# Where the second gate projection and the second half of the query projection stand in a linear-attention layer

## What was changed

TensorE's second half of the query projection moves from in front of `accumulate(4)` to in front of `accumulate(7)`. Both tiles of the second gate projection move from around `accumulate(7)` to behind the attention's products, where two `keep_clock` products are dropped. The splits of the query half on ScalarE and VectorE move behind those of `kv(7)`.

```diff
@@ TensorE
             accumulate(3)
             front(FCC + 3)
             kv(5)
-            q_projection(1)
             accumulate(4)
             pe.wait_ge(S["f_lo"], FCC + 4)
             kv(6)
             accumulate(5)
             kv(7)
             accumulate(6)
-            pe.wait_ge(S["u_added"], UB + 4)
-            u_projection(1, 0)
+            q_projection(1)
             accumulate(7)
-            u_projection(1, 1)
             pe.wait_ge(S["c_qlo"], 2)
             pe.wait_ge(S["c_sthi"], 1)
             attend_hi(0)
...
             attend_lo(0)
             attend_hi(1)
             attend_lo(1)
-            keep_clock(2, O0)
+            pe.wait_ge(S["u_added"], UB + 4)
+            u_projection(1, 0)
+            u_projection(1, 1)
             output_turn(0)
             output_turn(1)
@@ ScalarE
             kv_hi(4)
             kv_hi(5)
-            q_hi(1)
             kv_hi(6)
             kv_hi(7)
+            q_hi(1)
             act.preload_act_table(ACT.Sqrt)
@@ VectorE
             kv_lo(4)
             kv_lo(5)
-            q_lo(1)
             kv_lo(6)
             kv_lo(7)
+            q_lo(1)
```

## What the kernel has to compute

```python
q = relu(x @ Wq) / 4 ; k = relu(x @ Wk) / 4        # 16 heads of 16
v = x @ Wv           ; u = silu(x @ Wu)
kv  = einsum('bhlk,bhlv->bhkv', k, v)              # the state, over all 1024 tokens
out = einsum('bhlk,bhkv->bhlv', q, kv)
out = srms_norm(out) * u                           # per head
x = x + layernorm(out.reshape(B, L, D) @ Wo)
...
x = x + layernorm(L1_ffn(layernorm(x)))            # 8 experts, two picked per token
```

## Baseline

| what | before |
|---|---|
| time, median of 3 runs | 260.77 us (260.49 to 261.39) |
| profiled execution, slowest core | span 259.4 us |
| TensorE products busy | 246.0 us, 95% |
| VectorE busy | 181.0 us, 70% |
| ScalarE busy | 126.1 us, 49% |
| chain that ended last | TensorE 84%, VectorE 8%, issue 3% |
| granted clock of the slowest core | 0.999 |

### Profiler output for the unedited kernel

One profiled execution on the slowest core, in us unless ns is written; L12 is line 12 of the kernel. 1 busy time (PEld: TensorE's weight loads), 2 busy tenths in 40 slices (PEclk: granted clock), 3 DMA queues, 4 the chain that ended last, 5 costly groups with the idle time before them and its releaser, 6 DMA issues.

```text
span 259.4 us, 4132 instructions; the slowest of 8 cores (257.6 to 259.4 us)
## 1 busy us (share of the span) xinstructions
PE 246.0 (95%) x1473; PEld 211.5 (82%) x1473; DVE 181.0 (70%) x412; ACT 126.1 (49%) x236; POOL 94.0 (36%) x121
## 2 busy tenths in 40 slices
PE   8999789999999999999998999999999879999993
PEld 6788549888888888888877888889888548999992
DVE  3899988988989864427796352548974686548765
ACT  1589922556555533423604334653444464566323
POOL 2258456686776740004490002701300251510003
PEclk9999999999999999999999999999999999999999
DMA  5974400133230004000000049000000000000002
GB/s 130 216 192 127 121 0 5 61 121 104 82 107 14 3 15 187 3 0 0 3 0 1 0 138 324 5 3 0 0 0 3 0 0 4 0 0 3 0 3 81
DMA packets 8387, 13.32 MB, mean 51 GB/s; under 512 B 1408, under 2 KB 7456, under 8 KB 8112
## 3 DMA queue, kind: packets, MB, share of 16 engines
q1 hardware_dynamic: 8368, 13.06, 16.7%
HBM read 12.53 MB, written 0.52 MB: 50 GB/s over the span
## 4 chain that ended last, share of the span: by engine, by line
PE 84%; DVE 8%; issue 3%; ACT 2%; DMA 2%; POOL 0%; DVEq 0%; POOLq 0%
PE ps L363 26%; PE ps L365 25%; PE ps L364 25%; PE ps L373 2%; PE ps L379 2%; DMA x<-x_in 2%; DVE xn L992 1%; PE ps L647 1%; ACT qT L807 1%; PE ps L522 1%; PE ps L561 1%; POOL frstd L1613 0%; DVE ps L1128 0%; DVE fstats L975 0%; DVE x L1453 0%
## 5 line engine op out<-in xcount | busy, mean ns | idle before, releaser
L363 PE MATMUL ps<-xl,wfh 128*128 128x512 f32 (+1 forms) x136 | 52.5, 386 | 2.7 <-DVE xl L1000 1.4
L364 PE MATMUL ps<-xh,wfh 128*128 128x512 f32 (+1 forms) x136 | 51.8, 381 | 0.0
L365 PE MATMUL ps<-xh,wfl 128*128 128x512 f32 (+1 forms) x136 | 51.7, 380 | 0.0
L826 ACT ACTIVATE hh<-hid 128x512 fp32r<-128x512 f32 x32 | 20.2, 632 | 48.9 <-DVE hid L1170 48.9
L1176 DVE TENSOR_TENSOR hl<-hid,hh 128x512 fp32r<-128x512 f32 x32 | 29.5, 922 | 15.4 <-ACT hh L826 15.4
L365 PE MATMUL ps<-wfh,hl 128*128 128x256 f32 x128 | 36.2, 283 | 0.0
L364 PE MATMUL ps<-wfh,hh 128*128 128x256 f32 x128 | 36.2, 283 | 0.0
L363 PE MATMUL ps<-wfl,hh 128*128 128x256 f32 x128 | 36.0, 281 | 0.0
L1529 POOL TENSOR_TENSOR weight<-code,sc 128x384 f32<-128x384 fp8e4 x32 | 32.2, 1026 | 9.1 <-DVE code L1059 9.1
L1170 DVE TENSOR_TENSOR hid<-hid,ps 128x512 f32<-128x512 f32 x32 | 21.7, 677 | 19.7 <-PE ps L365 12.4
L363 PEld LDWEIGHTS ps<-xl,wfh 128*128 128x128 f32 x136 | 25.6, 188 | 7.5 <-DVE hid L1170 1.7
(11 more groups left out here) (211 smaller groups left out, 562.2 us busy)
## 6 DMA issues: line engine op xcount, KB each, us to landing
pk<-packed SPq DMA_DIRECT2D x16, 192.0 KB, 2.6
sc<-scales SPq DMA_DIRECT2D x16, 192.0 KB
w1raw<-w SPq DMA_DIRECT2D x1, 1408.0 KB, 8.6
w2raw<-w SPq DMA_DIRECT2D x1, 1408.0 KB, 12.1
x<-x_in SPq DMA_DIRECT2D x4, 256.0 KB, 4.9
wcraw<-wl SPq DMA_DIRECT2D x1, 1024.0 KB, 6.2
waraw<-wqkv SPq DMA_DIRECT2D x3, 256.0 KB, 5.0
out<-x SPq DMA_DIRECT2D x4, 128.0 KB, 1.9
```

The source lines that it names most:

```text
L363: pe.matmul(dst, ah, bl, start=start and k == 0, stop=False, skip_group_check=not group_check)
L364: pe.matmul(dst, ah, bh, start=False, stop=False, skip_group_check=not group_check)
L365: last = pe.matmul(dst, al, bh, start=False, stop=stop and k == n - 1, skip_group_check=not group_check)
L826: act.activation(hh[n % SLOTS][:], hid[par][:], ACT.Copy).then_inc(S["hid_hi"], 1)
```

## Forecast, written ahead of the run

The prediction took an alternating TensorE and VectorE chain to bound the kernel where the change acts. The state's 0.40 us later start was the only net term: 260.77 + 0.40 = 261.2 us, range 260.5 to 262.1.

## On the chip

Change in run time: +0.72%.

| | before | after |
|---|---|---|
| median, 7 runs each | 261.16 us (260.49 to 261.39) | 263.27 us |
| ratio | | 1.0072, 95% interval 1.0045 to 1.0099 |
| profiled execution, slowest core | span 259.4 us | span 261.0 us |

The kernel became slower by 0.7%, by the ratio about 1.9 us. The seven runs of before include four taken beside the changed kernel.

The account below looks back on a forecast made before the run.

Parts of the forecast that it names:

- no clear change: Whole kernel: 261.2 us; chance 0.64 of staying within 0.3%, 0.07 of faster, 0.29 of slower by over 0.3%.
- would start 0.40 us later: First VectorE step on the state: query's low part, queued ahead, ends at 200.53, so start moves from 200.17 to 200.57 us.
- TensorE would pause: Two new TensorE pauses: about 0.8 us before the fourth accumulation, awaiting the key/value rest, and about 1.2 us later.
- all steps keep their order and move by the same 0.40 us: Chain behind the state, through attention, head norm, gating and output turn: same order, every step 0.40 us later.
- neither removing the two clock-keeping products nor adding the gate projection's two tiles: Behind the attention: gate halves take 1.40 us, ending near 205.8; output turn waits for gating until about 206.4, so no cost.
- a way to a slower time: Attention's products: clock falls after both pauses, doubling roughly 3 us, about 264 us; chance of slower by over 0.3% was 0.29.

## Afterwards

### Why the prediction was wrong

The forecast was no clear change, 261.2 us within 260.5 to 262.1, and the kernel took 263.27 us against 261.16, a ratio of 1.0072 (1.0045 to 1.0099).

The main cause: without the gate projection around the last accumulation TensorE has nothing to do for 1.43 us between that accumulation and the attention's first product, and behind this pause the granted clock fell from 1.00 to 0.50 on six of eight cores of the profiled execution. Filling the pause with products of ones brought the time back to 261.4 us, ratio to the kernel before 1.0021 (0.9993 to 1.0048), and in ten executions no core's mean clock was under 0.993.

- The prediction said that the state's high part, the first of VectorE's four steps on the finished state, would start 0.40 us later, because VectorE has the query's low part queued ahead of it. That was right: the trace shows 0.44 us. Its worth in the time is too small to be shown: with the query half moved alone and the gate projection put into the pause the kernel took 261.24 us, ratio 1.0014 (0.9992 to 1.0036).
- It said that TensorE would pause for about 0.8 us ahead of the fourth accumulation and 1.2 us at the state. Roughly right, they were 0.68 and 1.43 us.
- It said that behind the state all steps keep their order and move by the same 0.40 us, and that neither removing the two clock-keeping products nor adding the gate projection's two tiles ahead of the output turn costs or saves time, since the tiles take 1.40 us and end before the gating does. This step failed. It took the lengths of the attention's products and of the tiles from rows at full clock. On the cores that kept their clock it holds: there the tiles took 1.47 us, and TensorE then waited 0.55 us for the gating before the output turn. On core 0 of the profiled execution all these products but the first eight ran at 0.50 of full clock, and the turn started 7.98 us after the state's high part instead of 5.87. The attention's products ended 1.63 us later and the tiles took 1.19 us more, and 0.71 us of the sum went into the wait for the gating, which leaves 2.11. The step counted the moved work only by its length, and not by what it had done in its old place, where it had kept TensorE busy while VectorE finished the state. With the gate projection moved alone, so that the state isn't late at all, the kernel took 263.38 us, ratio 1.0077 (1.0051 to 1.0104).
- The prediction named a way to a slower time: a fall of the clock behind the new pauses, which would double the attention's roughly 3 us and give about 264 us. The fall is what happened; it had a chance somewhere inside 0.29, which was too low. The size came near partly by luck. The attention's products cost 1.63 us and not 3, and the gate products, which it left out here, added 1.19.
- It did not tell apart which pause matters. A filler of 256 columns ahead of the fourth accumulation cut the pause there to 0.25 us and left 263.32 us, ratio 1.0083 (1.0055 to 1.0111), with five to seven cores under a mean clock of 0.992 in every execution. With only the pause at the state filled the loss was gone. So in these kernels the fall hangs on the pause at the state; the one of 0.68 us did not bring it alone, and without most of it the clock fell all the same.

What stays open is whether the gate projection could stand behind the attention at no loss in some other order. With it behind the first two output products and the pause unfilled, the output turn was released again but the output products ran at the low level; the profiled execution took 262.73 us and the five others 266.17 us and more.

### What to carry to other kernels

Ask of a piece of work that looks free to move which pause it fills; where the engine behind it is TensorE, that pause can cost more than its length, since the low clock afterwards lengthens whatever is queued (here from 0.12 to 0.21 us for a product of 256 columns). If real work must leave a pause, products of ones can stand in for it, as one and a half of them did here; check every core's mean clock, not only the slowest core's chain. Work put just ahead of a step on the critical path should still be off it at the lower clock.

### What the runs showed of the hardware that was not expected

The fall isn't the same on all cores of one execution. In the changed kernel cores 0 to 2, 4, 6 and 7 fell and cores 3 and 5 did not, though the pause at the state was 1.42 or 1.43 us on all eight. Core 0 fell inside the window 200 to 202 us, cores 6 and 7 only in 202 to 204, when TensorE had been at work again for over 2 us but for one wait of 0.20. Once low, the clock stayed so while TensorE was busy for all of 202 to 207 us on core 0. With the gate projection moved alone, the two waits of 1.13 and 0.61 us stand closer together, and all eight cores fell in each of six executions, against three to seven of eight in the seven executions of the changed kernel. Why the cores differ stays open.

Waits in other places did no such thing: in the kernel before, TensorE of core 6 was busy for only 0.81 of the two microseconds from 212 to 214, right behind two at 1.74, and its clock stayed at 1.00:

```profile
210.00:212.00 2.00, 1.74 (x5) 0.43 (x3) 1.86 (x7) 1.99 (x3) 1.07 (x2) 1.00 0.00 0
212.00:214.00 2.00, 0.81 (x5) 0.58 (x6) 1.64 (x7) 0.46 (x2) 1.88 (x3) 1.00 0.00 0
214.00:218.00 4.00, 3.84 (x28) 3.04 (x27) 2.53 (x9) 2.02 (x6) 0.15 (x1) 1.00 0.01 2
```

In the changed kernel the two microseconds ahead of the fall were no emptier, with 0.87 on core 0. So how little TensorE did in such a stretch doesn't by itself tell whether the clock will fall.
